# Graph layer and mixture of experts: starting 24 expert pairs from the first ten groups' counts, with four buffers of normalised rows

**Profiler page.** The page is one execution under the profiler, slowest core; times in us unless marked ns, Lnnn a source line. Parts: engine busy times, 40 slices in busy tenths (PEclk is TensorE's granted clock), DMA queues, the critical chain, the costliest instruction groups (busy, mean ns, idle before and its releaser), DMA issues.

```text
span 999.7 us, 25334 instructions
## 1 busy us (share of the span) xinstructions
PE 882.9 (88%) x6729; PEld 843.1 (84%) x6730; DVE 772.2 (77%) x2384; ACT 662.4 (66%) x1422; POOL 594.2 (59%) x469
## 2 busy tenths in 40 slices
PE   2448989898884599999999999999999999999993
PEld 1237777777773599999999999999999999999993
DVE  6878999999877477687777777777777777777771
ACT  2526666766663377677777777777777777777772
POOL 4250677777777764676646555646555655656554
PEclk9788888889885699999999999999999999999997
DMA  8655575757534744465646554555554554545543
GB/s 249 230 179 129 172 241 191 238 186 238 185 139 169 235 102 83 74 103 84 106 77 95 85 85 76 93 85 88 87 88 87 88 89 75 94 85 85 85 76 42
DMA packets 101079, 124.87 MB, mean 125 GB/s; under 512 B 16792, under 2 KB 78656, under 8 KB 100908
## 3 DMA queue, kind: packets, MB, share of 16 engines
q0 software_dynamic: 39904, 53.56, 31.2%
q1 hardware_dynamic: 60824, 69.98, 24.0%
q10 hardware_dynamic: 308, 0.85, 0.3%
HBM read 51.93 MB, written 72.42 MB: 124 GB/s over the span
## 4 chain that ended last, share of the span: by engine, by line
PE 71%; POOL 8%; issue 7%; DVE 5%; ACT 4%; DMA 3%; POOLq 0%; DVEq 0%; ACTq 0%; SPq 0%
PE psum L781 28%; PE psum L768 28%; POOL slots L571 8%; PE psum L677 5%; PE psum L755 4%; PE psum L663 3%; DMA out_dram<-ysb,yid 2%; PE psum L689 1%; ACT arena_x L1341 1%; ACT arena_z L1345 1%; PE psum L640 1%; DMA zin<-slots 1%; ACT zg_last L1345 1%; DMA arena_x<-in_dst_dram 1%; POOL out_dram L587 0%
## 5 line engine op out<-in xcount | busy, mean ns | idle before, releaser
L587 POOL DMA_INDIRECT out_dram<-ysb,yid x210 | 366.9, 1747 | 264.0 <-ACT ysb L1452 123.3
L768 PE MATMUL psum<-xh,w1s 128*128 128x256 f32 x1680 | 312.1, 286 | 1.0 <-ACT hact L1436 1.0
L768 PEld LDWEIGHTS psum<-xh,w1s 128*128 128x128 f32 x1680 | 258.0, 189 | 1.3 <-ACT hact L1436 1.3
L781 PE MATMUL psum<-w2h,hl 128*128 x840 | 237.6, 283 | 0.0
L781 PE MATMUL psum<-w2l,hh 128*128 x840 | 237.2, 282 | 0.0
L781 PE MATMUL psum<-w2h,hh 128*128 x840 | 236.2, 281 | 0.0
L768 PE MATMUL psum<-xl,w1s 128*128 128x256 f32 x840 | 235.7, 281 | 0.0
L1426 ACT ACTIVATE xf<-psum,bet,gam 128x256 f32<-128x256 f32 x210 | 107.3, 562 | 167.8 <-PE psum L755 167.4
L1436 ACT ACTIVATE hact<-psum,b1T 128x256 f32<-128x256 f32 x420 | 173.7, 466 | 2.8 <-PE psum L768 2.8
L1247 DVE TENSOR_TENSOR hl<-hact,hh 128x512 fp32r<-128x512 f32 x210 | 145.5, 693 | 35.0 <-ACT hh L1302 32.5
L571 POOL DMA_INDIRECT slots<-arena_z,pos x126 | 125.5, 996 | 70.2 <-issue 37.5
(11 more groups left out here) (198 smaller groups left out, 1177.7 us busy)
## 6 DMA issues: line engine op xcount, KB each, us to landing
zin<-slots SPq DMA_DIRECT2D x105, 260.0 KB, 3.1
arena_x<-in_x_dram SPq DMA_DIRECT2D x14, 512.0 KB, 5.4
out_dram<-arena_s SPq DMA_DIRECT2D x14, 512.0 KB, 3.3
arena_x<-in_x_dram SPq DMA_DIRECT2D x13, 384.0 KB, 4.6
out_dram<-arena_s SPq DMA_DIRECT2D x13, 384.0 KB
w1raw<-in_L_ffn_W_dram SPq DMA_DIRECT2D x8, 512.0 KB, 6.9
w2raw<-in_L_ffn_W_dram SPq DMA_DIRECT2D x8, 512.0 KB, 12.9
out_dram<-ysb,yid POOLq DMA_INDIRECT x210, 4.1
```

The lines of the kernel that those rows point to most:

```text
L587: pool.indirect_dma_start(out[:, :], bass.IndirectOffsetOnAxis(ap=yid[u % MB][:, n:n + 1], axis=0), ysb[u % YB][:, n, :], None, compute_op ...
L768: last = nc.tensor.matmul(bank[2 + 2 * b + q][:, m * PAIR:(m + 1) * PAIR], w1s[b][:, w, k, hb * P:(hb + 1) * P], xs[b][:, k * PAIR:(k + 1) ...
L781: last = nc.tensor.matmul(bank[6 + b][:, n * D:(n + 1) * D], hs[:, k * PAIR + n * P:k * PAIR + (n + 1) * P], ws[:, bass.ds(e, 1), k, :].re ...
```

**Timings so far.**

- median of 3 runs: 1001.21 us (1000.31 to 1002.21)
- profiled execution: 1001.43 us, span 999.7 us
- TensorE matmul busy: 882.9 us (88%)
- VectorE busy: 772.2 us (77%)
- ScalarE busy: 662.4 us (66%)
- GpSimd busy: 594.2 us (59%)
- mean granted TensorE clock: 0.93 of full speed

**Task.**

```python
N, D, E, H, K = 12500, 256, 8, 512, 2
W = zeros((D, D)).at[src, dst].set(edge_weight)        # only indices below 256 land
x = x + layernorm(x) @ W
z = layernorm(x)                                       # input of the experts
xn = layernorm(z) * gamma + beta
logits = xn @ Wr + br
top_vals, top_idx = top_k(logits, 2); w = softmax(top_vals)
for e in range(E):
    h = gelu(xn @ W1[e] + b1[e])
    y += (h @ W2[e] + b2[e]) * weight_of_expert_e
return x + y
```

**Modification.** The tables of the first 24 pairs are made during group 13 from the counts of groups 0 to 9, and use only pairs that these groups fill; tables of the remaining pairs are made from all counts, in steps that VectorE takes between its pair work (`more`, `reads`). Route and place of group 13 are also moved between the first pairs' work. The normalised rows have four buffers instead of three. The bias `b2` is loaded one row for a pair instead of all at once; `xf` and `hact` share memory with the low parts. GpSimd issues all sends of group 13 before the first scatter, as before.

```diff
-KNOWN = GROUPS - 2
+KNOWN = GROUPS - 4
+EARLY = 24
+TABLE_B = TABLE - EARLY
+AHEAD = 3
-RZ = 3
+RZ = 4
...
+            sp.wait_ge(early_tables_ready, 1)
+            for b in range(RZ):
+                sp.wait_ge(sent[b], 32 * G * len(range(b, KNOWN, RZ)))
+            for u in range(ZB):
+                load_z(pair_row(0, u), u)
...
+            for g in range(GROUPS - 1):
+                for _ in sends(g, g % RZ):
+                    pass
+            for _ in sends(GROUPS - 1, (GROUPS - 1) % RZ, full=False):
+                pass
...
-            for i in range(2):
+            pool.wait_ge(blanked, 48)
+            for i in range(AHEAD):
                 for u in range(UN):
                     scatter_add(i, u)
-            with pool.Fori(2, NPAIR // UN) as i:
+            pool.wait_ge(tables_ready, 1)
+            with pool.Fori(AHEAD, NPAIR // UN) as i:
...
+            pe.wait_ge(xT_ready, NP * GROUPS)
             turn_pair(0, 0)
             turn_pair(0, 1)
+            group(GROUPS, 0, x_side=False, older=False)
+            pe.wait_ge(early_tables_ready, 1)
+            es = experts(nc, pe, tile_i[:, 0, :], 0)
+            pe.wait_ge(zT_ready, NP * GROUPS)
...
             up(0, 0)
...
+            def early_tables():
+                t = Steps(dve, early_step, 12)
+                dve.wait_ge(rank_ready, KNOWN + 2)
+                dve.wait_ge(early_marks_ready, 1)
+                summed = bank[7][:, 72:72 + 3 * EARLY].rearrange("p (w n) -> p w n", w=3)
+                t.did(v.tensor_copy(tile_e[:, 0:EARLY], summed[:, 0, :]))
+                t.did(v.tensor_tensor(tile_i[:, 1, 0:EARLY], summed[0:1, 1, :], pair_rows[0:1, 0:EARLY], ALU.add))
+                t.then(v.tensor_tensor(since[:, 0:EARLY], pair_rows[0:1, 0:EARLY], summed[0:1, 2, :], ALU.subtract))
+                t.did(v.tensor_scalar(tile_i[:, 0, 0:EARLY], tile_e[0:1, 0:EARLY], float(E - 1), None, ALU.min))
+                t.then(v.tensor_scalar(turn_i[:, 0:EARLY], since[:, 0:EARLY], float((YB - 1) * PAIR), 16.0, ALU.is_lt, ALU.mult))
+                dve.sem_inc(early_tables_ready, 1)
...
-            def pair_step(i, u, es, left=UN):
+            def pair_step(i, u, es, left=UN, more=iter(()), reads=iter(()), steps=0, drain=False):
+
+                def fill():
+                    for _ in range(steps):
+                        next(more, None)
                 if left > 2:
                     x_high(i, u + 2)
+                next(reads, None)
+                if left > 2:
                     w_stage(i, u + 2, es[u + 2])
                     x_low(i, u + 2)
+                fill()
                 if left > 1:
                     h_low(i, u + 1, 0)
                 if left > 2:
                     meta(i, u + 2)
+                fill()
                 if left > 1:
                     h_low(i, u + 1, 1)
+                fill()
+                if drain:
+                    for _ in more:
+                        pass
                 y_rows(i, u)
-                y_bias(i, u, es[u])
+                y_bias(i, u)
...
+            router = route(last, last % RZ, full=False)
+            next(router)
             for q in range(2):
                 h_low(0, 0, q)
...
+            dve.wait_ge(sent[3], 32 * G * len(range(3, GROUPS, RZ)))
+            places = place(last, last % RZ)
+            tiles, marked, tables = late_tiles(), late_marks(), late_tables()
+            places_then_tiles = itertools.chain(tiles, places)
+            pair_step(0, 0, es, more=router, steps=2)
+            pair_step(0, 1, es, more=router, steps=2)
+            pair_step(0, 2, es, more=router, steps=2, drain=True)
+            pair_step(0, 3, es, more=places_then_tiles, reads=places, steps=2)
+            es = experts(nc, dve, tile_i[:, 0, :], 1)
+            pair_step(1, 0, es, more=places_then_tiles, steps=2, drain=True)
+            pair_step(1, 1, es, more=marked, reads=marked, steps=1)
+            pair_step(1, 2, es, more=marked, steps=1, drain=True)
+            pair_step(1, 3, es, more=tables, reads=tables, steps=1, drain=True)
```

More of the change, by code:

```diff
@@ L1 @@
+import itertools
 import numpy as np
@@ L169, in build @@
         front_ctx = ExitStack()
+        XG = G * D
+        ZG = G * ROW
+        ECT = EBLK * EROWS
+        arena_x = front("arena_x", [P, 3 * XG], F32)
         table = front("table", [P, KD, D], F32)
-        XG = G * D
-        arena_x = front("arena_x", [P, 3 * XG], F32)
+        arena_s = front("arena_s", [P, 2 * ECT], F32)
         stage_more = front("stage_more", [P, H], F32)
[L174 to L177, removed]
+        zg2 = front("zg2", [P, ZG], F32)
+        front("gap_a", [P, 72], F32)
+        zg3 = front("zg3", [P, ZG], F32)
+        bn6 = front("bn6", [P, 2, G, 6], F32)
+        mv = front("mv", [P, 2, G, 2], F32)
+        front("gap_b", [P, 110], F32)
+        zg0 = front("zg0", [P, ZG], F32)
+        zg1 = front("zg1", [P, ZG], F32)
         filler = front("filler", [P, 2, ROW], F32)
-        blank = front("blank", [P, 2 * FILLERS, META], F32)
-        iota_d = front("iota_d", [P, D], F32)
         ones = front("ones", [P, P], F32)
@@ L223, in build @@
-        alive = front("alive", [P, PICK], F32)
-        n_edge = front("n_edge", [P, 1], F32)
-        neg_no = front("neg_no", [P, PICK], F32)
-        tail_i = front("tail_i", [1, E], I32)
-        cnt_c = front("cnt_c", [E, 1], I32)
-        tiles_ci = front("tiles_ci", [E, 1], I32)
+        tail_i = front("tail_i", [1, E], I32)
+        known_i = front("known_i", [E, 1], I32)
+        full_i = front("full_i", [E, 1], I32)
+        full_c = front("full_c", [E, 1], F32)
+        full_b = front("full_b", [E, 1], BF16)
@@ L229, in build @@
+        done_c = front("done_c", [E, 1], F32)
+        cnt_i = front("cnt_i", [E, 1], I32)
+        tiles_i = front("tiles_i", [E, 1], I32)
         tiles_c = front("tiles_c", [E, 1], F32)
         tiles_b = front("tiles_b", [E, 1], BF16)
-        known_c = front("known_c", [E, 1], I32)
-        full_ci = front("full_ci", [E, 1], I32)
-        full_c = front("full_c", [E, 1], F32)
+        start_c = front("start_c", [E, 1], F32)
         ends_c = front("ends_c", [E, 1], F32)
-        stop_c = front("stop_c", [E, 1], F32)
+        rows_c = front("rows_c", [E, 1], F32)
@@ L236, in build @@
         jump_c = front("jump_c", [E, 1], F32)
[L237 to L242, removed]
+        skip_c = front("skip_c", [E, 1], F32)
+        marks = front("marks", [E, 3, TABLE_B], F32)
+        more_marks = front("more_marks", [E, TABLE_B], F32)
@@ new lines, in build @@
+        pair_rows = front("pair_rows", [P, TABLE_B], F32)
+        since = front("since", [1, TABLE_B], F32)
+        hot = zg3[:, 0:4 * D]
+        iota_d = zg3[:, 4 * D:5 * D]
+        pick8 = [zg3[:, 5 * D + i * PICK:5 * D + (i + 1) * PICK] for i in range(17)]
+        top, pkey, pw, valid, number, psf, pdf, beaten, alive, neg_no = pick8[0:10]
+        tkey, trow, tblock, pki, psi, pdi = [a.bitcast(I32) for a in pick8[10:16]]
+        wanted = pick8[16].bitcast(U32)
+        rest = 5 * D + 17 * PICK
@@ L257, in build @@
         diag_no = junk[:, 0:PICK * P].rearrange("p (j n) -> p j n", j=PICK)
-        later = [junk[:, 0:PICK * P], arena_z[:, 0:PICK * P]]
+        later = [junk[:, 0:PICK * P], zg2[:, 0:PICK * P]]
         newer = junk[:, PICK * P:PICK * P + KD * D].bitcast(I32).rearrange("p (k d) -> p k d", k=KD)
@@ L311, in build @@
         b1_in = sem("b1_in")
-        b2_in = sem("b2_in")
+        b2_in = [sem(f"b2_in{i}") for i in range(2)]
         lbias_mm = sem("lbias_mm")
@@ L447, in _, with next_z @@
             sp.dma_start(out[(TILES - 1) * P:N, :], x1g[0:LAST, G - 1, :]).then_inc(x1_out[1], 16)
-            for b in range(2):
-                for h in range(2):
-                    sp.wait_ge(x_in[b][h], 16 * GROUPS // 2 + 16 * (b + h == 2))
+            def next_z(i, u):
+                r = pair_row(i, u)
+                sp.wait_ge(zx_mm, UN * i + u - ZB + 1)
+                sp.wait_ge(meta_ready, UN * i + u - ZB + 1)
+                load_z(r, u)
+                if u < 2:
+                    load_b2(i - 1, u + 2)
+                else:
+                    load_b2(i, u - 2)
+            sp.wait_ge(sent[2], 32 * G * len(range(2, GROUPS, RZ)))
+            for u in range(ZB, UN):
+                next_z(0, u)
+            for u in range(UN):
+                next_z(1, u)
+            sp.wait_ge(blanked, 48)
             sp.wait_ge(tails_ready, 1)
@@ L458, in _ @@
                 sp.dma_start(slots[bass.ds(r, PAIR), :].rearrange("(n p) d -> p n d", p=P), filler[:, :, :]).then_inc(filled, 16)
-            for h in range(2):
-                sp.wait_ge(x1_out[h], 16 * (GROUPS + h))
+            for i in range(2, EARLY // UN):
+                for u in range(UN):
+                    next_z(i, u)
             sp.wait_ge(tables_ready, 1)
[L462 to L501, removed]
+            for b in range(RZ):
+                sp.wait_ge(sent[b], 32 * G * len(range(b, GROUPS, RZ)))
```

(175 more changed lines are left out.)

189 lines of the change are left out of this document (98 added, 91 removed).

**Outcome.** Run time went up by 2.1%.

The new kernel takes 1021.95 us (median of 3 runs, 1021.69 to 1026.75) against 1001.21 us before: ratio 1.0208, 95% interval 1.0187 to 1.0229. It is 20.7 us slower. The profiled execution of the new kernel is the longest of the three, 1026.75 us, span 1025.0 us; times taken from its rows add up to its own 25.3 us over the profiled execution before, and not to the 20.7 us between the medians.

What follows compares the result with a forecast made beforehand. Output scatters behind group 13's sends were to lose the 22 us head start and pace pairs until pair 15, +10 us in sum, then TensorE's pace as before: 1011 us, 8 times in 10 between 1001 and 1019 us.

Steps and rivals of the forecast that it cites:

- The head start: Between front and pair stage: the first pair starts near 314 us instead of 336, some 22 us earlier.
- The late first scatter: GpSimd's queue: group 13's sends end near 369 us, 9 us later; VectorE halts at the fifth pair until near 375 us.
- The serial scatters: Output scatters of pairs 0 to 7 and 9 to 11 go singly, 7.4 us each; pair 11 has landed at 453 us.
- the sum: At pair 15's result, due near 443 us before, waiting for pair 11's landing at 453 us: +10 us.
- TensorE's pace behind the chain: Later pairs, behind the serial scatters: TensorE sets the pace as before, 6.11 us a pair.
- The way to the other side: Group 13 placed by 335 us, serial scatters 7.0 us: pair 15 freed near 437 us, kernel about 995 us; faster 0.15.

**Why the prediction was right in direction and too small in size.**

The main cause of the slowdown: all sends of group 13 stand ahead of the first scatter, and they wait for places that VectorE now makes piecemeal between its pair work. The first scatter starts at 373.49 us instead of 360.04 us. With four result buffers the fifth pair can't store its result before that scatter has landed, so VectorE halts for 24.51 us and TensorE for 23.2 us, which is more than the 19.5 us of head start that the first pairs had gained. Behind the halt the serial scatters, which began 13.5 us later than before, held the pair stage back further, to 21.0 us behind the kernel before at pair 15. With only the sends of group 13 moved between the later scatters, the kernel took 998.54 us instead of 1021.95 us, and the halt was gone.

- **The head start.** Forecast: about 22 us, as the first pair no longer waits for the tables. It was 19.5 us at the first result (330.28 us against 349.82 us). Right but for some 2.5 us: the logits of group 13, which now stand behind the turns of two pairs, came 3.75 us later than before (317.07 us against 313.32 us).
- **The late first scatter.** Forecast: group 13 placed at about 348 us, the first scatter at 369 us, VectorE halted at the fifth pair until 375 us. Measured: GpSimd's wait for the places ended at 355.72 us, the first scatter started at 373.49 us and the halt ended at 379.41 us. The mechanism was right; the first scatter was 4.5 us later than forecast, as the places came late (the sends themselves took 17.8 us and not the 21 forecast). VectorE's first pair step began at 325.39 us and not at 319 us (314 + 5), and the places were written at 354.70 us, near the end of the fifth step and not in its middle. The forecast's own terms, 314 + 5 + 4.5 x 6.1, give 346.5 us and not 348 us.
- **The serial scatters.** Forecast: 7.4 us a serial pair, pairs 0 to 7 and 9 to 11 serial, pair 15's result at 453 us, 10 us late. Those pairs were serial, but at 7.8 us each for pairs 0 to 7 (427.84 less 373.49, over seven) and 8.7 us for pairs 9 to 11 (457.91 less 431.69, over three). Pair 15's result came at 463.96 us, 21.0 us late in the profiled execution. Of the 11 us beyond the forecast, 4.5 are the later first scatter, 2.5 the intervals of pairs 0 to 7 and 4.0 those of pairs 9 to 11. These two sizes, the start and the interval, are the step of the sum that failed: its +10 us should have been about twice that. For the interval the forecast had read a mean of 7.8 us from the kernel before, and took 7.4 us without a reason. The 8.7 us belong to the longest execution: in the new kernel with shifted tiles, profiled at 1021.04 us, pairs 0 to 7 took 7.8 us each, pairs 9 to 11 took 7.7 us each, and pair 15's result came at 461.49 us. The share of the serial chain was tested by itself: with the first eight scatters free of each other the halt stayed at 24.34 us, but pair 15 was 7.2 us late and the kernel took 1013.66 us. Why most intervals are longer than the 7.0 us seen between some pairs of the kernel before was not settled; it wasn't the bias loads, since without them pairs 0 to 7 still took 7.7 us each and the kernel 1022.21 us.
- **TensorE's pace behind the chain.** Forecast: as before. This step was wrong: a pair took 6.188 us instead of 6.123 us between pairs 48 and 100, which is 3.6 us by the end. TensorE was busy throughout at the full granted clock, so its matmuls followed one another more slowly. It wasn't the bias traffic: without it the step was 6.190 us. Shifting tiles changed the step in both kernels (6.161 us in the new one, 6.072 us in the one before, which then took 996.28 us), so their place matters. Some 0.02 us of the 0.065 us lie in the second layer and go with the place of its tiles: it took 2.880 us a pair instead of 2.860 us, and 2.853 us with the new kernel's tiles shifted back. The other 0.047 us lie in the first layer (2.955 us instead of 2.908 us), and the shift left them there; their cause stays open.
- **The way to the other side.** The faster outcome was tied to an early placing of group 13. Placing it in the first two pairs, with all sends still ahead of the scatters, gave a first scatter at 364.32 us and 1016.25 us: better by 5.7 us, and still slower than before. This isn't the exact condition of that outcome, places by 335 us and scatters 7.0 us apart: the places were ready at 344.82 us, the sends of group 12 held GpSimd until 342.05 us, and pairs 0 to 7 took 7.9 us each. Moving the sends, and not the placing, is what brought the time under 1001 us.

The range ended at 1019 us; the median is 3 us beyond it. The forecast named the right queue but let its first scatter start too early, priced its serial pairs below the mean that it had read itself, and took it for granted that rearranged tiles leave TensorE's step alone.

**What to carry to other kernels.**

An early start of a stage is worth only as much as the slots in which its results can wait: follow the first result to the queue that must carry it away, and count how many results fit until that queue is free. Work that is put off into another engine's loop (here the placing of the last group) can hold up a third engine's queue in program order; put what must drain buffers ahead of what only the end of the stage needs, or weave the two. Price a chain of serial transfers by the mean of its intervals in the trace, and go below it only with a reason.

**What the runs showed of the hardware that was not expected.**

The place of a matmul's operands in SBUF changed TensorE's pace at the same granted clock. Moving tiles alone changed the step of a pair by 0.8% in the kernel before (6.123 to 6.072 us, 852 to 858 matmuls in 100 us) and by 0.4% in the new one (6.188 to 6.161 us, 842 to 845 matmuls). With `xh`, `xl`, `hh`, `hl` and the results moved by 1664 bytes the kernel before gained 0.7% (996.28 us against 1002.50 us), of which the step explains about 4.6 us (6.072 us instead of 6.123 us over 90 pairs). The two layers answer apart, as TensorE's timeline shows (us a pair, mean of the 51 or 52 pairs between 640 and 960 us):

| kernel | first layer | second layer |
|---|---|---|
| before | 2.908 | 2.860 |
| new | 2.955 | 2.880 |
| new, shifted | 2.956 | 2.853 |
| before, shifted | 2.836 | 2.881 |

`hh` and `hl` begin at a multiple of 2048 bytes in the kernel before and in the new one shifted, and 1664 bytes beyond one in the other two: the second layer follows that in both kernels. The first layer doesn't: it became faster when `xh` and `xl` left the multiple in the kernel before, and stayed as it was when its tiles came to one in the new kernel.

The weight loads between 700 and 800 us (second column after the bar: mean ns of one) tell the same of the second layer. First the kernel before, then the new one shifted, then the one before shifted:

```profile
L768 PEld LDWEIGHTS psum<-xl,w1s 128*128 128x128 f32 x133 | 24.9, 187 | 0.0
L781 PEld LDWEIGHTS psum<-w2h,hh 128*128 128x128 f32 x128 | 24.1, 188 | 0.0
```

```profile
L781 PEld LDWEIGHTS psum<-xl,w1s 128*128 128x128 f32 x132 | 25.2, 191 | 0.0
L794 PEld LDWEIGHTS psum<-w2h,hh 128*128 128x128 f32 x128 | 24.2, 189 | 0.0
```

```profile
L769 PEld LDWEIGHTS psum<-xl,w1s 128*128 128x128 f32 x130 | 24.4, 188 | 0.0
L782 PEld LDWEIGHTS psum<-w2h,hh 128*128 128x128 f32 x136 | 26.0, 192 | 0.0
```

In the new kernel unshifted both took 191 to 192 ns. In the second layer 188 to 189 ns go with the multiple of 2048 bytes and 192 ns with the other place. In the first layer the length of the loads doesn't tell the pace: they took 187 ns at 2.908 us a pair and 188 ns at 2.836 us. What rule is behind it, these runs don't tell.
